# The last two pairs of a graph attention kernel, interleaved at its end

### Which function is being tuned?

```python
output = einsum('bni,io->bno', feature, weight)
q = einsum('bni,io->bno', feature, wq)
k = einsum('bni,io->bno', feature, wk)
alpha = einsum('bno,bmo->bnm', q, k)
alpha = maximum(alpha, 0.0) * (graph != 0)
alpha = softmax(alpha, axis=1)
x = layernorm(x + einsum('bnm,bmo->bno', alpha, output), axis=-1)
```

### What was edited?

Only the end of each engine's program differs. Pair 62 keeps its seven V products; pair 63's V is computed as eight products of whole blocks, placed between and after them. The last product of pair 62 (S4, which gives C22) and all of pair 61's attention come before most of pair 63's; pair 62's attention stands ahead of pair 63's C22. The probabilities of pairs 62 and 63 are divided on GpSimd. The last three pairs' normalisations are shared among ScalarE, VectorE and GpSimd, and one of the last stores is issued by ScalarE's queue. The core of the diff:

```diff
@@ tensor
-            for k in range(4):
+            for k in range(2):
                 half(rounds - 1, k)
-            attend(rounds, -1)
+            last_pairs()
+            def last_pairs():
...
+                v_product(A11, 0, 1, v_a, opens=True)
...
+                v_product(S2, 0, 1, v_b, opens=True)
...
+                last_product(x_of(A11), w_of(A11, P, BANK), y_a[:, 0:HALF + P], opens=True)
...
+                v_product(S1, 0, 1, v_c, opens=True)
...
+                v_product(S3, 0, 1, v_b)
...
+                v_product(A12, 0, 1, v_a)
...
+                v_product(A22, 0, 1, v_b)
...
+                v_product(S4, 0, 1, v_c)
+                attend(r, 1)
+                last_product(x_of(A12), w_of(A12, P, BANK), y_a[:, 0:HALF + P])
+                last_product(x_of(S1), w_of(S1, 3 * P, BANK), y_a[:, HALF + P:BANK])
+                last_product(x_of(A22), w_of(A22, 3 * P, BANK), y_a[:, HALF + P:BANK])
...
+                last_product(x_of(A11), last_b12, y_b[:, 0:HALF], opens=True)
+                last_product(x_of(A12), b22, y_b[:, 0:HALF])
...
+                last_product(last_a21, w_of(A11, P, P + HALF), y_b[:, HALF:BANK])
+                last_product(x_of(A22), w_of(A12, P, P + HALF), y_b[:, HALF:BANK])
...
+                for b in range(2):
+                    attend_batch(tail_attended[b], b, (p_hi, p_lo), (v_hi[0], v_lo[0]))
...
+                last_product(last_a21, last_b12, y_c[:, 0:HALF], opens=True)
+                last_product(x_of(A22), b22, y_c[:, 0:HALF])
...
+                for b in range(2):
+                    pe.wait_ge(last_v_lo, b + 1)
+                    attend_batch(attended[b], b, (last_p_hi, last_p_lo), (v_hi[1], v_lo[1]))
@@ vector, its end
+            residual_one(pairs - 2, 0, x_in[2], x_sum[0], tail_attended[0])
+            dve.wait_ge(last_v_hi, 1)
+            low(v_lo[1][:, HALF:3 * HALF], y_b, v_hi[1][:, HALF:3 * HALF]).then_inc(last_v_lo, 1)
+            dve.wait_ge(tail_p_hi_done, 2)
+            for b in range(2):
+                last = nc.vector.scalar_tensor_tensor(out=last_p_lo[:, b, :], in0=last_expd[:, b, :],
...
+            residual_one(pairs - 2, 1, x_in[2], x_sum[0], tail_attended[1])
+            dve.wait_ge(last_v_hi, 2)
+            low(v_lo[1][:, 3 * HALF:2 * d], y_c[:, 0:HALF], v_hi[1][:, 3 * HALF:2 * d]).then_inc(last_v_lo, 1)
...
+            residual_one(pairs - 1, 0, x_in[3], x_sum[1], attended[0])
...
+            residual_one(pairs - 1, 1, x_in[3], x_sum[1], attended[1])
...
+            nc.vector.tensor_scalar(neg_mean[1][:, one], x_sum[1][:, one], -1.0 / d, 0.0, ALU.mult, ALU.add).then_inc(own_mean, 1)
...
+            nc.vector.tensor_scalar(batch, batch, neg_mean[1][:, one], 0.0, ALU.add, ALU.add).then_inc(own_centred, 1)
...
+            nc.vector.scalar_tensor_tensor(out=squares[:, 1, :], in0=batch, scalar=1.0, in1=batch, op0=ALU.mult, op1=ALU.mult,
...
+            nc.vector.tensor_scalar(var_eps[1][:, :], square_sum[1][:, :], 1.0 / d, EPS, ALU.mult, ALU.add
...
+            nc.vector.tensor_scalar(batch, batch, rstd[1][:, one], 0.0, ALU.mult, ALU.add).then_inc(last_normalised[4], 1)
+            nc.vector.tensor_scalar(x_in[3][:, 0, :], x_in[3][:, 0, :], neg_mean[1][:, 0:1], rstd[1][:, 0:1], ALU.add, ALU.mult
@@ gpsimd, its end
+            pool.wait_ge(last_inv, 1)
...
+                last = nc.gpsimd.tensor_scalar(last_p_hi[:, b, :], last_expd[:, b, :], last_row_inv[:, b:b + 1], 0.0,
...
+                last = nc.gpsimd.tensor_scalar(x_in[1][:, b, :], x_in[1][:, b, :], rstd[1][:, b:b + 1], offset[1][:, b:b + 1],
...
+            nc.gpsimd.tensor_tensor(rstd[1][:, :], var_eps[1][:, :], minus_half[:, :], ALU.pow).then_inc(last_rstd, 1)
```

More of the change, by code:

```diff
@@ L97, in graph_attention_layernorm @@
         expd = sb("expd", [P, 2, nodes])
+        last_neg_max, last_row_sum, last_row_inv = (
+            sb("last_neg_max", [P, 2]), sb("last_row_sum", [P, 2]), sb("last_row_inv", [P, 2]))
         banks = ctx.enter_context(nc.psum_tensor("banks", [P, 8, BANK], F32))
@@ L111, in each_chunk @@
             return t[:, blocks, :, :].rearrange("p k c n -> p c k n")
+        last_n = slice(P, 2 * P)
+        last_w = raw[0][:, 0:2, :]
+        last_p_hi, last_p_lo = xo_hi0[:, A11, :, 0:P], xo_lo0[:, A11, :, 0:P]
+        last_a21 = xo_hi0[:, A11, :, last_n], xo_lo0[:, A11, :, last_n]
+        last_b12 = xo_hi0[:, S2, :, :], xo_lo0[:, S2, :, :]
+        last_kept = raw[1][:, 4, :].rearrange("p (a b) -> p a b", a=2)
+        last_expd = raw[1][:, 5, :].rearrange("p (a b) -> p a b", a=2)
+        tail_attended = v_a, v_b
         def block_of(t, h, g):
@@ L172, in graph_attention_layernorm @@
         residual_done, mean_done, var_done = sem("residual_done"), sem("mean_done"), sem("var_done")
+        last_w_loaded, last_v_done = sem("last_w_loaded"), sem("last_v_done")
+        last_x_hi, last_x_lo, last_w_hi, last_w_lo = (
+            sem("last_x_hi"), sem("last_x_lo"), sem("last_w_hi"), sem("last_w_lo"))
+        last_masked, last_max, last_exp, last_inv = (
+            sem("last_masked"), sem("last_max"), sem("last_exp"), sem("last_inv"))
+        tail_p_hi_done, last_p_lo_done = sem("tail_p_hi_done"), sem("last_p_lo_done")
+        last_c11_hi, last_c11_lo, last_v_hi, last_v_lo = (
+            sem("last_c11_hi"), sem("last_c11_lo"), sem("last_v_hi"), sem("last_v_lo"))
+        last_normalised = [sem(f"last_normalised{i}") for i in range(5)]
+        last_mean, last_squared = sem("last_mean"), sem("last_squared")
+        own_mean, own_centred, own_squared = sem("own_mean"), sem("own_centred"), sem("own_squared")
+        last_var, last_rstd = sem("last_var"), sem("last_rstd")
         x_sums = [sem(f"x_sums{s}") for s in range(2)]
@@ L266, in _ @@
                 half(rounds - 2, k)
-            for k in range(4):
+            half(rounds - 1, 0)
+            sp.wait_ge(x_lo_a[0], rounds * 4 - 2)
+            sp.wait_ge(x_lo_s[0], rounds * 4 - 2)
+            sp.dma_start(last_w, w[:, 0:2, HALF:d]).then_inc(last_w_loaded, 16)
+            for k in range(1, 3):
                 half(rounds - 1, k)
-            half(rounds, 0)
+            sp.wait_ge(last_normalised[0], 1)
+            sp.dma_start(out_q[pairs - 3, :, :, :], x_in[1][:, :, :]).then_inc(stored[1], 16)
             for b in range(2):
-                sp.wait_ge(normalised, pairs + b)
-                sp.dma_start(out_q[pairs - 1, :, b, :], x_in[3][:, b, :]).then_inc(stored[3], 16)
+                sp.wait_ge(last_normalised[1 + b], 1)
+                sp.dma_start(out_q[pairs - 2, :, b, :], x_in[2][:, b, :]).then_inc(stored[2], 16)
+            sp.wait_ge(last_normalised[4], 1)
+            sp.dma_start(out_q[pairs - 1, :, 1, :], x_in[3][:, 1, :]).then_inc(stored[3], 16)
             for s in range(4):
-                sp.wait_ge(stored[s], rounds * 16 + (16 if s == 3 else 0))
+                sp.wait_ge(stored[s], rounds * 16 + (16 if s >= 2 else 0))
         @block.tensor
@@ L503, in attend, with last_product, attend_batch @@
                     last.then_inc(attn_done, 1)
+            def last_product(left, right, to, opens=False):
+                return product(to, left, right, opens).then_inc(last_v_done, 1)
+            def attend_batch(to, b, p_parts, v_parts):
+                cols = slice(b * d, (b + 1) * d)
+                (ph, pl), (vh, vl) = p_parts, v_parts
+                for t, (p, v) in enumerate([(ph, vh), (ph, vl), (pl, vh)]):
+                    last = nc.tensor.matmul(to, p[:, b, :], v[:, cols], start=t == 0, stop=t == 2)
+                last.then_inc(attn_done, 1)
@@ new lines, in last_pairs, with x_of, w_of @@
+            def last_pairs():
+                r, k = rounds - 1, 2
+                n, group = pairs - 2 - FIRST, rounds * 2 - 2
+                def x_of(place):
+                    return xo_hi[1][:, place, :, last_n], xo_lo[1][:, place, :, last_n]
+                def w_of(place, c0, c1):
+                    return wy_hi[:, place, :, c0:c1], wy_lo[:, place, :, c0:c1]
+                b22 = wr_hi[:, S4 - S2, :, :], wr_lo[:, S4 - S2, :, :]
+                pe.wait_ge(y_c11_lo, n + 2)
+                pe.wait_ge(v_c11_lo, n)
+                v_product(A11, 0, 1, v_a, opens=True)
+                pe.wait_ge(v_c21, n)
+                pe.wait_ge(alpha_added, n)
+                v_product(S2, 0, 1, v_b, opens=True)
+                pe.wait_ge(y_lo_done, group * 3 + 2)
+                last_product(x_of(A11), w_of(A11, P, BANK), y_a[:, 0:HALF + P], opens=True)
+                pe.wait_ge(v_c12, n)
+                pe.wait_ge(y_dc21_lo, group + 1)
+                v_product(S1, 0, 1, v_c, opens=True)
+                pe.wait_ge(v_u2, n + 1)
+                v_product(S3, 0, 1, v_b)
+                pe.wait_ge(v_s1, n + 1)
+                pe.wait_ge(y_lo_done, group * 3 + 3)
+                v_product(A12, 0, 1, v_a)
+                pe.wait_ge(v_u3, n + 1)
+                v_product(A22, 0, 1, v_b)
+                pe.wait_ge(v_c22, n + 1)
```

(216 more changed lines are left out.)

### Where does the old version spend its time?

One profiled execution on the slowest core, in us unless ns is written; L12 is line 12 of the kernel. 1 busy time (PEld: TensorE's weight loads), 2 busy tenths in 40 slices (PEclk: granted clock), 3 DMA queues, 4 the chain that ended last, 5 costly groups with the idle time before them and its releaser, 6 DMA issues.

```text
span 847.5 us, 19902 instructions
## 1 busy us (share of the span) xinstructions
PE 833.2 (98%) x5797; PEld 807.4 (95%) x5797; DVE 719.4 (85%) x1810; ACT 628.6 (74%) x1643; POOL 636.9 (75%) x695
## 2 busy tenths in 40 slices
PE   9999999999999999999999999999999999999994
PEld 6989999999999999999999999999999999999993
DVE  6988888988888888888888888888888988888974
ACT  5557777777777777777777777777777777777767
POOL 2778787778778778778778778778778778778431
PEclk9999999999999999999999999999999999999997
DMA  8124343344344344444344444344444344443323
GB/s 300 47 84 155 129 147 130 120 131 151 133 140 133 119 129 151 134 139 133 124 129 146 137 135 138 120 130 144 136 136 141 123 129 139 143 130 131 92 77 125
DMA packets 54729, 112.52 MB, mean 133 GB/s; under 512 B 4272, under 2 KB 12464, under 8 KB 54704
## 3 DMA queue, kind: packets, MB, share of 16 engines
q1 hardware_dynamic: 54416, 111.69, 40.5%
q10 hardware_dynamic: 288, 0.52, 0.2%
HBM read 78.64 MB, written 33.55 MB: 132 GB/s over the span
## 4 chain that ended last, share of the span: by engine, by line
PE 95%; DVE 3%; ACT 1%; issue 1%; POOL 0%; POOLq 0%; ACTq 0%; DVEq 0%
PE banks L283 83%; PE banks L502 10%; PE banks L509 1%; DVE xo_lo L879 1%; PE banks L507 1%; DVE wy_lo L879 0%; DVE m_lo L879 0%; ACT squares L683 0%; DVE mt L1082 0%; ACT expd L662 0%; ACT p_hi L672 0%; DVE x_in L1015 0%; DVE v_lo L879 0%; DVE yt L882 0%; DVE yt L923 0%
## 5 line engine op out<-in xcount | busy, mean ns | idle before, releaser
L283 PE MATMUL banks<-xo_hi,m_hi 128*128 128x256 f32 (+1 forms) x884 | 249.8, 283 | 0.6 <-DVE yt L882 0.4
L283 PE MATMUL banks<-xo_hi,m_lo 128*128 128x256 f32 (+1 forms) x884 | 250.3, 283 | 0.0
L283 PE MATMUL banks<-xo_lo,m_hi 128*128 128x256 f32 (+1 forms) x884 | 250.1, 283 | 0.0
L283 PE MATMUL banks<-wy_hi,xo_hi 128*128 128x384 f32 (+1 forms) x528 | 177.6, 336 | 1.2 <-DVE wy_lo L879 1.1
L283 PE MATMUL banks<-wy_hi,xo_lo 128*128 128x384 f32 (+1 forms) x528 | 177.7, 337 | 0.0
L283 PE MATMUL banks<-wy_lo,xo_hi 128*128 128x384 f32 (+1 forms) x528 | 176.7, 335 | 0.0
L283 PEld LDWEIGHTS banks<-xo_hi,m_hi 128*128 128x128 f32 x884 | 166.7, 189 | 2.0 <-DVE yt L882 0.7
L1219 POOL TENSOR_TENSOR xo_lo<-raw,xo_hi 128x768 fp32r<-128x768 f32 x120 | 168.4, 1404 | 0.0
L283 PEld LDWEIGHTS banks<-xo_hi,m_lo 128*128 128x128 f32 x884 | 166.3, 188 | 0.6
L283 PEld LDWEIGHTS banks<-xo_lo,m_hi 128*128 128x128 f32 x884 | 166.1, 188 | 0.7
L882 DVE TENSOR_TENSOR vt<-banks,vt 128x256 f32<-128x256 f32 x310 | 129.3, 417 | 34.4 <-PE banks L283 30.5
(11 more groups left out here) (121 smaller groups left out, 1892.9 us busy)
## 6 DMA issues: line engine op xcount, KB each, us to landing
x_in<-in_x SPq DMA_DIRECT2D x64, 512.0 KB, 4.2
out_y<-x_in SPq DMA_DIRECT2D x63, 512.0 KB, 3.0
raw<-in_xt SPq DMA_DIRECT2D x62, 512.0 KB, 3.3
adj_in<-in_adjt SPq DMA_DIRECT2D x64, 128.0 KB, 2.4
wqt_raw<-in_wqt SPq DMA_DIRECT2D x4, 256.0 KB, 5.2
w_raw<-in_w SPq DMA_DIRECT2D x2, 512.0 KB, 7.0
wkt_raw<-in_wkt ACTq DMA_DIRECT2D x2, 256.0 KB, 4.5
wkt_raw<-in_wkt SPq DMA_DIRECT2D x2, 256.0 KB, 6.2
```

The source lines that it names most:

```text
L283: last = nc.tensor.matmul(to, lt[:, c, :], rt[:, c, :], start=opens and c == n == 0, stop=c == 1 and n == 2, skip_group_check=not opens)
```

### How fast was the old version?

| | before |
|---|---|
| median of three runs | 850.05 us (849.76 to 850.07) |
| profiled execution, its own time | 849.28 us |
| its span, first to last instruction | 847.5 us |
| TensorE busy | 833.2 us (98%) |
| VectorE busy | 719.4 us (85%) |
| ScalarE busy | 628.6 us (74%) |
| GpSimd busy | 636.9 us (75%) |
| mean granted TensorE clock | 0.994 |

### What was predicted before the run?

TensorE's work, then its 4.18 us idle during pair 63's softmax, bound the end. With 18.5 us of work TensorE ends at 835.3; 1 us of waits puts the residual near 837.0, norms take 4.1: 3.8 us gained, 846.2 us, range 844.2 to 848.4.

### What happened to the run time?

Change in run time: -0.64%.

The changed kernel takes 844.48 us (median of six runs, 843.75 to 845.05) against 849.95 us before in the same comparison. The ratio is 0.9936, with a 95% interval of 0.9926 to 0.9947: 4.5 to 6.3 us faster, and clear of noise. The profiled execution took 843.75 us, its span 841.9 us.

What follows compares the result with a forecast made beforehand.

Steps and rivals of the forecast that it cites:

- The change fills the idle stretch with work: Near the end, TensorE idles 4.18 us during pair 63's softmax before its attention; the change was to fill this.
- TensorE's work of 18.5 us and 1 us of waits behind it: From pair 62's first V product: products 6.3, 6.3 and 1.4 us, attentions 4.5; 1 us allowed for VectorE's order.
- The two 128-wide products: Two of pair 63's products on TensorE, priced at the 256-wide cost: 1.4 us, an upper estimate if no slower.
- Scores complete some 8 us before the last V block, so the softmax hides: Pair 63's softmax was to hide behind the four remaining V products and pair 62's attention, scores complete some 8 us early.
- VectorE works through a fixed order: Pair 63's low probabilities and last low V part come behind pair 62's residuals on VectorE; 1 us allowed for that wait.
- 4.1 us from the last residual to the last normalisation: Last norms estimated at 4.1 us against 3.6, with VectorE centring, squaring and scaling one batch, then scaling the other.
- The last residual ends 4.3 us earlier, so the end does: Last residual near 837.0 us instead of 841.3, 4.3 us earlier; with longer norms the end moves forward about 3.8 us.
- The strongest way to a slower kernel, a clock that falls early and doubles 10 us of work: Interleaving makes TensorE wait, clock falls to 0.50 around pair 62's last products, about 854 us; chance of slower 0.05.

### Why was the prediction right, and where its terms were off?

The forecast was 846.2 us, the measured time 844.48 us: inside the range (844.2 to 848.4), near its lower end. The main cause of the 5.5 us is that pair 63's scores are complete early enough for its softmax to run beside TensorE's remaining work. By the traces, counted from pair 62's first V product, pair 63's attention starts 4.06 us earlier and, at the full clock, takes 0.95 us less; the span ends 5.0 us earlier. With the same products, blocks and shared norms, but the three score products at TensorE's end, the kernel took 850.06 us, as long as the one before (849.84 us in that comparison), and the wait ahead of the last attention was back at 4.06 us. It was not VectorE's order in that experiment: with pair 62's residuals and a low part of V moved ahead of the softmax on VectorE it still took 849.74 us.

- **"The change fills the idle stretch with work": right.** Before, TensorE waited 4.18 us for pair 63's softmax and then attended at the lower of its clock's two levels (granted clock 0.50); after, the trace shows no idle time there, the attention's first matmul starts 0.19 us behind the last V matmul's start, and the granted clock is 1.00. The forecast needed the early scores for this, and one run shows that filling alone isn't enough: with 18 matmuls of zeros in the old wait, the attention got the full clock, ended 1.2 us earlier, and the kernel took 849.53 us against 849.73.
- **TensorE's work of 18.5 us and 1 us of waits behind it: the work right, the waits too large.** From pair 62's first V product to the end of pair 63's attention the changed kernel takes 18.85 us, against 19.5 forecast. The two 128-wide products, which no row had priced, took 1.29 us, where 1.4 was put down as an upper estimate. The waits came to about 0.3 us. (That a 256-wide product takes 0.71 us stands in the trace of the kernel before, 824.80 to 825.51 us, and not in the rows ahead of the prediction.)
- **"Scores complete some 8 us before the last V block, so the softmax hides": the mechanism right, the time wrong.** The prediction's own prices give 5.8 us from the scores to the end of the last V block (4 x 0.71 + 1.50 + 2 x 0.71), and the trace shows 5.7 us (827.40 to 833.10). The softmax hid, but its low probabilities ended at 832.96 us, 0.05 us before the attention began. It was not the softmax alone that took so long: GpSimd's high probabilities were done at 830.60 us, and VectorE idled 1.34 us (to 831.13) at pair 62's first residual, behind which its low ones stand.
- **"VectorE works through a fixed order" behind pair 62's residuals: the mechanism right.** When pair 62's attention was moved behind pair 63's last block, TensorE's work unchanged, VectorE idled 2.75 us at pair 62's first residual and the attention of pair 63 began 1.43 us later; the kernel took 846.19 us. This is what having pair 62's attention ahead of the last C22 is worth.
- **4.1 us from the last residual to the last normalisation: too long.** It measured 3.48 us (835.71 to 839.19), as good as the 3.63 us before. This and the waits are the mis-sized terms, 0.6 and 0.7 us: together with a last store 0.2 us longer (2.7 for 2.5 us) they account for the forecast gain of 3.8 us against 5.0 us in the traces from pair 62's first V product on. The median's 5.5 us holds 0.5 us more, which the interval (4.5 to 6.3 us) doesn't tell from nothing.
- **"The last residual ends 4.3 us earlier, so the end does": right in its outcome, incomplete as an account of the kernel before.** The forecast took the last residual to set the end. With the matmuls of zeros the last residual ended 1.2 us earlier and the end stayed: ScalarE, which had put pair 63's exponents and probabilities ahead of pair 62's squares, normalised pair 62 until 841.1 us and squared pair 63 only then. The trace of the kernel before has the same on ScalarE's timeline:

```profile
839.62 1.52 ACT L691 ACTIVATE x_in<-x_in,offset,rstd 128x512 f32<-128x512 f32 x2 [1.28 <-POOL offset L1280]
841.04 0.19 ACT L866 ACTIVATE neg_mean<-x_sum 128x1 f32<-128x1 f32 x1
...
841.98 0.19 ACT L866 ACTIVATE neg_mean<-x_sum 128x1 f32<-128x1 f32 x1
```

The last residual was done at 841.33 us and ScalarE took it up at 841.98. So two chains of nearly the same length ended the kernel before: through ScalarE's queue and, with 0.65 us to spare, through TensorE's attention. That fits the two runs in the old order: the matmuls of zeros won nothing, and with pair 63's norm alone shared as in the change the kernel took 849.29 us against 849.84 (95% interval of the ratio 0.9986 to 1.0004), its last residual waiting for TensorE as before. Both at once, in the old order, were not tried. That the end moved with the residual all the same owes to ScalarE's new order, which the forecast does not price: pair 62's normalisation now runs from 835.98 us, behind pair 63's square, and nothing of pair 63 waits for it.
- **The shared norms** bring little in the new order: with pair 63's norm back on ScalarE the kernel took 845.22 us, 0.7 us above the change by the medians and 0.26 us in the traces; the intervals of the two overlap.
- **The strongest way to a slower kernel, a clock that falls early and doubles 10 us of work:** it didn't happen. The granted clock was 1.00 in every stretch up to 836 us. By the prediction's own terms this rival's time would be 856.2 us (846.2 plus 10), not the 854 it gives.

How much of the gain the whole blocks bring by themselves (ten products in place of seven, so that the scores are complete after four of them) was not taken apart from the order that they allow. Nor was GpSimd's share, which divides the probabilities of pairs 62 and 63 and normalises pair 61 in the changed kernel and in each of its variants: with the scores late it wins nothing, but whether the gain needs it stays open.

### What carries over to other kernels?

At the end of a pipelined kernel, look for the last softmax: order TensorE's products so that the scores come first and the value blocks behind them, even at the price of more products; the price here was 18 more matmuls for 5 us. Before crediting an idle wait with its length, look for a second chain of nearly the same length: here filling the wait, or sharing the last norms among engines, gave nothing alone. And check every in-order queue for an operation that waits on something late while ready work stands behind it; one attention moved by 1.4 us of TensorE's work moved the end by as much.

### What did the runs show of the hardware?

- A 128-wide matmul in fp32r with its weight load starts 0.11 us after the one before (826.01, 826.12 in the changed kernel's timeline); the 256-wide ones start 0.12 us apart. At a granted clock of 1.00 and with a new weight for each matmul, halving the width from 256 saved almost nothing: 1.29 us for two products against 1.42.
- The two operations that make the low probabilities took 0.96 us with GpSimd's normalisation of another pair running beside them (GpSimd 837.13 to 838.79 us, in the run with the scores last and VectorE's other work moved ahead) and 0.80 us in the other run with the scores last, where GpSimd was in the same work, but 0.60 to 0.62 us where GpSimd was idle. The Trainium skill, "SBUF — State Buffer", in "Who interferes with whom", has VectorE share a pair of ports with GpSimd under an exclusive lock; the 0.20 and 0.36 us would fit that, though no run here separates the lock from another cause.
- Matmuls of zeros kept the granted clock up: from 838 to 840 us it was 1.00 behind them and 0.50 without them, where TensorE had idled 4.18 us, and the attention's first matmul took 0.50 us against 0.80.
